# Last stage of a per-sample convolution: units of four channels in place of two, with 8 KB reads and one write per half unit

## The diff under test

A unit becomes four channels (4 MB). Partition p holds 16 rows of channel p div 32, read as four pieces of 8 KB by four DMAs of 1 MB. There are 4 buffers for what is read, of 4 MB each: two of their own, and the tiles head and rest; x_tile is no longer used. The unit is normalised and written in two halves of 8 rows per partition: two activations of the same size as before per half, and one DMA of 2 MB in pieces of 16 KB. Each half has a result buffer of its own, as large as one of the two before. The refill of a read buffer is issued when both halves of its unit are normalised, ahead of the write of the second half. Of the reads ahead of the stage, two units (8 MB) instead of five units of 2 MB need not wait for the end of the convolution. The scale and shift of a partition are now picked out of four channels.

```diff
@@ -56,11 +56,12 @@
     BANK = 512
     CHUNKS = TILES * 4
     RING_OUT = 2
-    RING_IN = 8
-    PAIR = 2
-    UNITS = CO // PAIR
-    HALF = WIN * X // 2
-    UNIT = PAIR * FLAT
+    RING_IN = 4
+    QUAD = 4
+    UNITS = CO // QUAD
+    STRETCH = WIN * X
+    UNIT = QUAD * FLAT
+    HALVES = 2
 
     assert TILES % 2 == 0 and CI == TILES
@@ -85,7 +86,7 @@
         flat_tile = arena[:, :, :].rearrange("p (s k) x -> p s (k x)", s=RING_OUT)
         x_tile = sb("x_tile", [P, 2, LOADED, W])
 
-        ahead = sb("ahead", [P, 4, UNIT])
+        ahead = sb("ahead", [P, 2, UNIT])
 
 
         head = sb("head", [P, 2, WIN + 1, ROW], F32R)
@@ -93,20 +94,18 @@
...
-        w_each = ahead[:, 3, 0:K * TAPS * CO * 4].rearrange("p (k s o r f) -> p k s o r f", k=K, s=TAPS, o=CO, r=2)
...
-        def as_units(tensor, n):
+        w_each = ahead[:, 1, 0:K * TAPS * CO * 4].rearrange("p (k s o r f) -> p k s o r f", k=K, s=TAPS, o=CO, r=2)
...
+        def as_unit(tensor):
...
-            return [flat[:, i * UNIT:(i + 1) * UNIT] for i in range(n)]
...
-        read_tile = [ahead[:, i, :] for i in range(4)]
-        read_tile += [x_tile[:, :, :, :].rearrange("p s v x -> p (s v x)")[:, 0:UNIT]]
-        read_tile += as_units(head, 2) + as_units(rest, 1)
+            return flat[:, 0:UNIT]
...
+        read_tile = [ahead[:, i, :] for i in range(2)] + [as_unit(head), as_unit(rest)]
...
-        k_rows = ahead[:, 1, 0:2 * KS * P].rearrange("p (r v g i) -> p r v g i", r=2, v=KS, g=G)
-        ident = ahead[:, 2, 0:P]
+        k_rows = ahead[:, 0, FLAT:FLAT + 2 * KS * P].rearrange("p (r v g i) -> p r v g i", r=2, v=KS, g=G)
+        ident = ahead[:, 0, 2 * FLAT:2 * FLAT + P]
...
@@ -290,27 +288,23 @@
 
 
             def read(b, u, slot, i):
-                src = raws[i][bass.ds(b - i * B // 2, 1), bass.ds(PAIR * G * u, PAIR * G), 0:TILES * WIN * X]
-                src = src.rearrange("b (c q) (h x) -> (b c) h q x", c=PAIR, x=HALF)
-                for c in range(PAIR):
-                    dst = read_tile[slot][c:P:PAIR, :].rearrange("p (q x) -> p q x", q=G)
-                    sp.dma_start(dst, src[c, :, :, :]).then_inc(read_loaded[slot], 16)
-
-            def write(b, u, slot):
-                dst = out[bass.ds(b, 1), bass.ds(PAIR * u, PAIR), :, :]
-                dst = dst.rearrange("b c (h r) x -> (b c) h (r x)", h=P // PAIR)
-                slot = slot % RING_OUT
-                for c in range(PAIR):
-                    sp.dma_start(dst[c, :, :], flat_tile[c:P:PAIR, slot, :]).then_inc(out_written[slot], 16)
+                src = raws[i][bass.ds(b - i * B // 2, 1), bass.ds(QUAD * G * u, QUAD * G), 0:TILES * STRETCH]
+                src = src.rearrange("b (c q) (t x) -> q (b c) t x", c=QUAD, x=STRETCH)
+                for q in range(G):
+                    dst = read_tile[slot][:, q * STRETCH:(q + 1) * STRETCH]
+                    sp.dma_start(dst, src[q, :, :, :]).then_inc(read_loaded[slot], 16)
+
+            def write(b, u, half):
+                dst = out[bass.ds(b, 1), bass.ds(QUAD * u, QUAD), :, :]
+                dst = dst.rearrange("b c (t h r) x -> h (b c t) (r x)", t=TILES, h=HALVES)
+                sp.dma_start(dst[half, :, :], flat_tile[:, half, :]).then_inc(out_written[half], 16)
 
             for s in range(2):
                 sp.wait_ge(raw_written[s], 16 * TILES // 2)
             for s in range(RING_IN):
-                if s == 3:
+                if s == 1:
                     sp.wait_ge(w_sum_chain, W_SUM_STEPS * B)
-                if s == 4:
-                    sp.wait_ge(rest_ready, B * TILES)
-                if s == 5:
+                if s == 2:
                     sp.wait_ge(pair_done, PAIRS * B * TILES)
                 read(0, s, s, 0)
             for s in range(2):
@@ -320,11 +314,13 @@
 
 
                 for s in range(RING_IN):
-
-                    sp.wait_ge(normalised, 2 * (UNITS * b + RING_IN * v + s) + 2)
-                    if next_b is not None:
-                        read(next_b, RING_IN * next_v + s, s, i)
-                    write(b, RING_IN * v + s, s)
+                    u = UNITS * b + RING_IN * v + s
+                    for half in range(HALVES):
+
+                        sp.wait_ge(normalised, 2 * HALVES * u + 2 * half + 2)
+                        if half == HALVES - 1 and next_b is not None:
+                            read(next_b, RING_IN * next_v + s, s, i)
+                        write(b, RING_IN * v + s, half)
 
             for i in range(2):
                 with sp.Fori(i * B // 2, (i + 1) * B // 2 - 1) as b:
@@ -337,7 +333,7 @@
...
-                sp.wait_ge(out_written[s], 16 * PAIR * B * UNITS // RING_OUT)
+                sp.wait_ge(out_written[s], 16 * B * UNITS)
...
@@ -478,24 +474,24 @@
 
             act.wait_ge(varsum_ready, 1)
             nc.scalar.activation(by_channel[:, 2, :], by_channel[:, 1, :], ACT.Sqrt).then_inc(sqrt_ready, 1)
-            act.wait_ge(scale_ready, PAIR)
+            act.wait_ge(scale_ready, 2)
 
             def normalise(b, v, first=False):
                 for s in range(RING_IN):
 
-                    act.wait_ge(read_loaded[s], 16 * PAIR * (UNITS // RING_IN * b + v) + 16 * PAIR)
-                    so = s % RING_OUT
-                    if not first or s >= RING_OUT:
-
-                        act.wait_ge(out_written[so], 16 * PAIR * (UNITS // RING_OUT * b + RING_IN // RING_OUT * v + s // RING_OUT))
-                    elif s == 0:
-                        for i in range(2):
-                            act.wait_ge(raw_written[i], 16 * B * TILES // 2)
+                    act.wait_ge(read_loaded[s], 16 * G * (UNITS // RING_IN * b + v) + 16 * G)
                     c = bass.ds(RING_IN * v + s, 1)
-                    source = read_tile[s].rearrange("p (r f w x) -> p f r w x", r=2, f=2, x=X)
-                    for f in range(2):
-                        nc.scalar.activation(norm_tile[:, so, f, :, :, :], source[:, f, :, :, :], ACT.Relu,
-                                             bias=unit_shift[:, c], scale=unit_scale[:, c]).then_inc(normalised, 1)
+                    source = read_tile[s].rearrange("p (r f h w x) -> p h f r w x", r=2, f=2, h=HALVES, x=X)
+                    for half in range(HALVES):
+                        if not first or s > 0:
+
+                            act.wait_ge(out_written[half], 16 * (UNITS * b + RING_IN * v + s))
+                        elif half == 0:
+                            for i in range(2):
+                                act.wait_ge(raw_written[i], 16 * B * TILES // 2)
+                        for f in range(2):
+                            nc.scalar.activation(norm_tile[:, half, f, :, :, :], source[:, half, f, :, :, :], ACT.Relu,
+                                                 bias=unit_shift[:, c], scale=unit_scale[:, c]).then_inc(normalised, 1)
 
             normalise(0, 0, first=True)
             normalise(0, 1)
@@ -520,8 +516,9 @@
...
-            for c in range(PAIR):
-                nc.vector.tensor_reduce(parity[:, c:c + 1], ident[:, c:P:PAIR], AX_X, ALU.add).then_inc(parity_set, 1)
+            for c in range(QUAD):
+                nc.vector.tensor_reduce(quarter_of[:, c:c + 1], ident[:, c * TILES:(c + 1) * TILES], AX_X,
+                                        ALU.add).then_inc(quarter_of_set, 1)
...
@@ -687,11 +684,15 @@
...
-            dve.wait_ge(parity_set, PAIR)
-            for j, (of, to) in enumerate(((scale, unit_scale), (shift, unit_shift))):
-                link(nc.vector.tensor_scalar(unit_part[:, j, :], of[:, 0:CO:PAIR], parity[:, 0:1], None, ALU.mult))
-                nc.vector.scalar_tensor_tensor(out=to[:, :], in0=of[:, 1:CO:PAIR], scalar=parity[:, 1:2],
-                                               in1=unit_part[:, j, :], op0=ALU.mult, op1=ALU.add).then_inc(scale_ready, 1)
+            dve.wait_ge(quarter_of_set, QUAD)
+            for of, to in ((scale, unit_scale), (shift, unit_shift)):
+                link(nc.vector.tensor_scalar(to[:, :], of[:, 0:CO:QUAD], quarter_of[:, 0:1], None, ALU.mult))
+                for c in range(1, QUAD):
+                    last = nc.vector.scalar_tensor_tensor(out=to[:, :], in0=of[:, c:CO:QUAD], scalar=quarter_of[:, c:c + 1],
+                                                          in1=to[:, :], op0=ALU.mult, op1=ALU.add)
+                    if c < QUAD - 1:
+                        link(last)
+                last.then_inc(scale_ready, 1)
...
```

More of the change, by code:

```diff
@@ L132, in dynamic_conv_batchnorm_relu @@
         shift = sb("shift", [P, CO])
-        parity = sb("parity", [P, PAIR])
+        quarter_of = sb("quarter_of", [P, QUAD])
         unit_scale = sb("unit_scale", [P, UNITS])
         unit_shift = sb("unit_shift", [P, UNITS])
-        unit_part = sb("unit_part", [P, 2, UNITS])
         ps = ctx.enter_context(nc.psum_tensor("ps", [P, 8, BANK], F32))
@@ L152, in dynamic_conv_batchnorm_relu @@
         k_rows_set = sem("k_rows_set")
-        parity_set = sem("parity_set")
```

(1 more changed line is left out.)

## The computation

```python
# x (8, 32, 512, 512), kernels (4, 32, 32, 3, 3), all float32
pooled = x.mean(axis=(2, 3))
att = softmax(pooled @ w_att.T + b_att, axis=1)               # (8, 4)
k_comb = einsum('bk,koiuv->boiuv', att, kernels)              # one kernel per sample
out = vmap(conv 3x3, stride 1, padding 'SAME')(x, k_comb)     # (8, 32, 512, 512)
mean, var = out.mean(axis=(0, 2, 3)), out.var(axis=(0, 2, 3))
out = (out - mean) * (gamma * rsqrt(var + 1e-5)) + beta       # per channel, over the whole batch
return maximum(out, 0)
```

## Baseline

| | us |
|---|---|
| median of 3 runs (lowest to highest) | 4310.91 (4304.75 to 4322.37) |
| the profiled execution, its time | 4318.97 |
| the profiled execution, its span | 4316.9 |
| first activation of the last stage starts | 3018.0 |
| TensorE busy, all before the last stage | 2890.5 |
| ScalarE busy, whole span | 2714.8 |
| one activation of the last stage | 2.2 |
| issue to landing of an output write of 1 MB (median) | 12.5 |
| issue to landing of a raw read of 1 MB (median) | 9.4 to 9.9 |

### Its profile

The page is one execution under the profiler, slowest core; times in us unless marked ns, Lnnn a source line. Parts: engine busy times, 40 slices in busy tenths (PEclk is TensorE's granted clock), DMA queues, the critical chain, the costliest instruction groups (busy, mean ns, idle before and its releaser), DMA issues.

```text
span 4316.9 us, 41784 instructions
## 1 busy us (share of the span) xinstructions
PE 2890.5 (67%) x12320; PEld 2312.6 (54%) x12320; DVE 2384.7 (55%) x2226; ACT 2714.8 (63%) x1826; POOL 4.5 (0%) x14
## 2 busy tenths in 40 slices
PE   0999999999999999999999999998000000000000
PEld 0888788787778877887777888886000000000000
DVE  2778878877887888887778888877000000000000
ACT  7777677777777777777777776554444444344445
POOL 0000000000000000000000000000000000000000
PEclk5999999999999999999999999999555555555555
DMA  9999999999999999999999997668999999999999
GB/s 366 295 292 293 266 294 290 284 299 290 269 312 294 291 271 299 296 277 288 284 268 301 293 296 224 196 198 291 403 404 398 399 403 406 404 403 408 406 409 392
DMA packets 332520, 1376.40 MB, mean 319 GB/s; under 512 B 37328, under 2 KB 37584, under 8 KB 250576
## 3 DMA queue, kind: packets, MB, share of 16 engines
q1 hardware_dynamic: 295632, 1107.68, 80.5%
q10 hardware_dynamic: 36864, 268.45, 15.2%
HBM read 838.06 MB, written 536.87 MB: 319 GB/s over the span
## 4 chain that ended last, share of the span: by engine, by line
PE 41%; DMA 36%; ACT 7%; SPq 5%; issue 5%; DVE 5%; ACTq 0%; DVEq 0%
PE ps L743 41%; DMA out_dram<-arena 20%; DMA x_tile<-in_x_dram 15%; ACT arena L497 4%; DVE rest L585 3%; ACT head L398 3%; SPq L256 2%; SPq L297 2%; DMA arena<-in_x_dram 2%; SPq L304 1%; DVE stats L604 0%; DVE rest L599 0%; DVE sample_mv L618 0%; DVE w_sum L569 0%; DVE rest L595 0%
## 5 line engine op out<-in xcount | busy, mean ns | idle before, releaser
L743 PE MATMUL ps<-head,w_head 128*128 128x512 f32 x4096 | 1124.3, 396 | 18.7 <-DVE head L592 18.5
L743 PE MATMUL ps<-rest,w_head 128*128 128x512 f32 x4096 | 1124.7, 396 | 8.4 <-DVE rest L599 7.5
L743 PE MATMUL ps<-head,w_rest 128*128 128x512 f32 x4096 | 1121.4, 395 | 0.6 <-DVE w_rest L578 0.5
L585 DVE TENSOR_TENSOR rest<-x_tile,head 128x2560 fp32r<-128x2560 f32 x256 | 723.4, 2826 | 496.6 <-ACT head L398 495.8
L743 PEld LDWEIGHTS ps<-head,w_head 128*128 128x128 f32 x4096 | 769.5, 189 | 210.3 <-issue 28.4
L743 PEld LDWEIGHTS ps<-rest,w_head 128*128 128x128 f32 x4096 | 766.0, 188 | 207.5 <-DVE rest L599 27.8
L743 PEld LDWEIGHTS ps<-head,w_rest 128*128 128x128 f32 x4096 | 770.9, 188 | 186.1 <-DVE w_rest L578 2.0
L398 ACT ACTIVATE head<-x_tile 128x2560 fp32r<-128x2560 f32 x256 | 644.8, 2519 | 341.2 <-DMA x_tile<-in_x_dram 249.3
L418 ACT ACTIVATE arena<-ps 128x1024 f32<-128x1024 f32 x512 | 515.2, 1016 | 422.5 <-PE ps L743 420.5
L604 DVE BATCH_NORM_STATS2 stats<-arena 128x512 f32 (+1 forms) x1024 | 633.0, 681 | 14.4 <-ACT arena L418 6.6
L381 ACT ACTIVATE arena<-arena 128x2048 f32<-128x2048 f32 x256 | 490.3, 1916 | 35.2 <-DMA arena<-in_x_dram 30.7
(11 more groups left out here) (67 smaller groups left out, 162.8 us busy)
## 6 DMA issues: line engine op xcount, KB each, us to landing
arena<-in_x_dram SPq DMA_DIRECT2D x256, 1024.0 KB, 11.8
raw_conv<-arena ACTq DMA_DIRECT2D x256, 1024.0 KB, 9.5
out_dram<-arena SPq DMA_DIRECT2D x256, 1024.0 KB, 12.5
x_tile<-in_x_dram SPq DMA_DIRECT2D x768, 256.0 KB, 5.9
ahead<-raw_conv SPq DMA_DIRECT2D x128, 1024.0 KB, 9.9
x_tile<-in_x_dram SPq DMA_DIRECT2D x256, 320.0 KB, 5.4
head<-raw_conv SPq DMA_DIRECT2D x64, 1024.0 KB, 9.8
x_tile<-raw_conv SPq DMA_DIRECT2D x32, 1024.0 KB, 9.7
```

Source lines behind the costliest of these rows:

```text
L585: nc.vector.tensor_tensor(split_view(rest, slot), x_view(slot), split_view(head, slot).bitcast(F32), ALU.subtract).then_inc(rest_ready, 1)
L743: last = nc.tensor.matmul(ps[:, 4 * slot + bank, :], w[:, s, :], part[:, slot, 2 * bank:2 * bank + 2, at:at + X], start=(i == 0 and s == 0 ...
```

## On the chip

The edit cost 51.9% of the run time.

| | before | after |
|---|---|---|
| median (lowest to highest), us | 4316.64 (4304.75 to 4351.31), 4 runs | 6546.71 (6530.98 to 6567.45), 4 runs |
| ratio to before, 95% interval | | 1.5189 (1.5118 to 1.5259) |
| profiled execution, span, us | 4316.9 | 6565.7 |
| mean DMA throughput, GB/s | 319 | 210 |

The kernel takes half as long again, where 4350 us was forecast with a range up to 4392 us. TensorE, VectorE and ScalarE are busy for nearly the same time as before (2890.5, 2384.7 and 2714.8 us before; 2894.6, 2385.9 and 2715.2 us after). The last stage starts 22 us later (3040.3 us instead of 3018.0); all else that was added lies in that stage. The windows that answer to the earlier trace rows have the same columns: busy us of each engine, granted clock, DMA share, GB/s.

What follows compares the result with a forecast made beforehand. DMA engines were taken to bound the last stage: a loop of 11.14 + 10.25 = 21.4 us, 0.7 us more, adds 42 us over some 60 units, less read-ahead some 5 us, slack may return a little: 4350 us, range 4278 to 4392.

Steps and rivals of the forecast that it cites:

- A unit of four channels was to occupy the 16 engines for 20.2 us: Last stage: 10.25 us of reads and twice 4.96 us of writes per unit, where the chain now advances by 20.7 us.
- The size of a piece as the measure of a read's cost: Last stage: transfers costed per piece, 0.172 us per 4 KB read, 0.320 us per 8 KB, 0.62 us per 16 KB write.
- The engines were to run dry for some 1.2 us per unit: Last stage, second write's landing: one 2 MB write queued, 4.96 us, against a turn of 6.2 us; the loop becomes 21.4 us.
- An 8 KB read was to take 7% less than two of 4 KB: Last stage's reads: an 8 KB piece at 0.320 us, against 0.172 us per 4 KB read.
- the 30 us that were forecast for the transfers: Last stage: by transfers alone, at 20.2 us per unit instead of 20.7, it would shrink by some 30 us.
- The other side, 4280 us: Last stage: first read starts early enough to cover the gap, units take 20.2 us; 0.18 for faster by over 0.5%.

## Review

### Why the prediction was wrong: the reads ran on four engines of sixteen

The main cause of the 6546.71 us is one line, the grouping of a read. The change reads a quarter of four channels per DMA, and the DRAM side of that transfer has the four channels as its outermost dimension, where it had 64 before. Four of the 16 DMA engines then carry all reads: between writes the trace shows a throughput of 109 GB/s and a DMA share of a quarter, against 437 GB/s while a write runs. The records of single pieces show exactly four 8 KB reads in flight for 718 of the 1000 us from 4000 us on. Each of the four engines has, per unit of four channels, 128 of the 8 KB reads at 0.345 us and 16 of the 16 KB writes at 0.62 us, 54.1 us of the 56.3 us that a unit takes. The parts of a write on the other twelve engines are done in some 5 us; the write lands 38 us after its issue, as its parts on those four wait behind the reads. Three runs around the changed kernel bear it out:

| outermost count of a read, DRAM side | last stage | kernel, us |
|---|---|---|
| 2 (a read cut into two channels each) | reads alone 52 GB/s, two in flight | 9033.14 (one run) |
| 4 (the change) | reads alone 109 GB/s, four in flight | 6546.71 |
| 32 (read by channel into 32 neighbouring partitions) | all engines at work, DMA share 0.96 | 4963.13 |
| 32 (read by channel into every fourth partition) | DMA share 0.92 | 4464.66 |

Point by point:

- **A unit of four channels was to occupy the 16 engines for 20.2 us.** This is the step that failed. The sum divided every transfer by 16 engines, because the profile before showed 16 engines busy; whether the new shape keeps them busy was not asked. With four engines for the reads, those four have 54.1 us of work in a unit, and a unit took 56.3 us. The shape stood in the diff.
- **The size of a piece as the measure of a read's cost.** It hides a second way to lose. With each channel read into 32 neighbouring partitions all engines worked, and an 8 KB read took 0.63 us on average, 0.64 in the median; with the same reads scattered over every fourth partition it took 0.36 us on average, 0.31 in the median, and the kernel was 498 us faster. Nearly all of the slow reads had no write in flight beside them, so the writes, whose order in DRAM also changed, were not the cause. The Trainium skill, page "SBUF — State Buffer", section "Door 1: The DMA port swizzle", says that 32 neighbouring partitions reach 8 of the 16 ports through which DMA enters SBUF, and all 128 reach 16; by its table of ports every fourth partition reaches all 16 as well. The doubled time and its end agree. The changed kernel itself did not pay this: each of its reads went to all 128 partitions, four pieces at a time, and a piece took 0.345 us.
- **The engines were to run dry for some 1.2 us per unit, with too little in the queue when a unit's second write lands.** The mechanism was right, and could only be seen once the reads were mended. With channels interleaved and the change's order (write, 4 MB read, write) the DMA share was 0.92 of units of 23.3 us, 1.9 us idle; with the reads issued two by two, so that 2 MB of reads and 2 MB of writes alternate, it was 1.00 and a unit took 20.7 us. The kernel went from 4464.66 to 4302.45 us. The term was undersized: the order cost 2.6 us per unit in all, of which 1.9 idle and some 0.5 (512 x 17 ns / 16) in reads that took longer on average, 360 instead of 343 ns.
- **An 8 KB read was to take 7% less than two of 4 KB.** Taken from stores to DRAM at 0.320 us, this did not carry over to reads. In the kernel that reads by channel, into interleaved partitions and by halves, an 8 KB read took 343 ns on average, against 2 x 173 for two of 4 KB: 1% less, since even the medians (309 against 2 x 159) differ by only 3%. That takes away nearly all of the 30 us that were forecast for the transfers: with the reads spread over engines and partitions and the order mended, the unit of 20.7 us compares with 20.8 before, and the last stage of 1300.2 us with 1298.9 in the profiled executions. The ratio of that kernel to before, 0.9963 (0.9929 to 0.9998), is thus not shown to come from the larger pieces.
- **The other side, 4280 us.** This rival weighed the same two things as the forecast, the transfers against the order of the queue; neither allowed for engines that get no part of a read.

What stays open: why single reads take far longer than the median, up to 2.2 us of 0.16 before and 1.6 us of 0.31 in the changed kernel. No run was made for it.

### What to carry to other kernels

When a DMA is regrouped, look first at the outermost dimension that each of its sides is left with, and then at which partitions it touches: here a count of 4 in front left the reads 4 of 16 engines, at pieces of 8 KB, and 32 neighbouring partitions about halved the speed of engines that all worked. A DMA share far below 1 in a stage that waited for nothing but transfers (0.37), with a throughput floor at a round fraction of the peak (109 of 437 GB/s), was the sign of the first; a share near 1 with low throughput (0.96 at 266 GB/s) was the sign of the second. Where transfers set the time, try to keep enough queued behind every landing to last for the turn of a buffer (landing, compute, issue, start); alternating equal reads and writes of 2 MB brought the share from 0.92 to 1.00 here.

### What the runs showed of the hardware that was not expected

- Reads with an outermost count of 4 on the DRAM side ran at 109 GB/s, with 2 at 52, where all engines gave 437: 26 to 27 GB/s per engine, in proportion.
- Reads on few engines also held up the engine that issues them: the sync engine sat for 10.97 us in issuing one read on four engines, and for some 9.3 us in each of several on two, where a read on 16 engines took a median of 0.35 to 0.68 us to issue.
- The median times of a piece were nearly proportional to its size: 159, 309 and 611 ns for 4, 8 and 16 KB. By these medians larger pieces than 4 KB would give 3 to 4% at most.
- An 8 KB read into 32 neighbouring partitions took a median of 0.64 us instead of 0.31, with all engines busy, so the DMA share alone (0.96) doesn't show the loss.
